# Feed forward of a decoder layer: quantised values rescaled once in float32, the halves of x split after its transposition, h multiplied in float32

### What does this kernel compute?

```python
def fp4_quant_dequant(x):                       # blocks of 16 along the last dim
    xb = x.reshape(shape[:-1] + (shape[-1] // 16, 16))
    scale = jnp.maximum(jnp.max(jnp.abs(xb), axis=-1, keepdims=True) / 6.0, 1e-12)
    idx = jnp.searchsorted(_MID, jnp.abs(xb / scale))
    return (_GRID[idx] * jnp.sign(xb / scale) * scale).reshape(shape)

def fp4_linear(x, w):
    return jnp.einsum('bsk,nk->bsn', fp4_quant_dequant(x), fp4_quant_dequant(w))

gate = fp4_linear(x, w_gate)                    # w_gate, w_up: 704 x 256
y = fp4_linear(x, w_up)
h = jax.nn.silu(gate) * y
x = _layernorm(x + fp4_linear(h, w_down))       # w_down: 256 x 704
```

### Which lines change?

A quantised value is multiplied by its whole scale once, in float32, and the split into halves moves or goes. For x, one transposition in float32 fills half a PSUM bank; ScalarE copies it out as float32r (the high half), and VectorE subtracts that copy from PSUM (the low half, `split_xt`), after `hidden` in its order. For gate and up weights the same is done bank by bank (`split_banks`). h and the down weights are no longer split: six transpositions for twelve, and one float32 matmul per chunk for three float32r ones. The splitting of scales is removed (for x a copy of the scales remains). The semaphores are renumbered to suit.

```diff
-def split_scales(nc, dve, sem, value, t, s_hi, s_lo, blocks):
-    s = t["s"][:, 0:blocks]
-    nc.vector.tensor_scalar(s_hi.bitcast(I32), s.bitcast(I32), -(1 << 14), None, ALU.bitwise_and).then_inc(sem, 1)
-    dve.wait_ge(sem, value)
-    return nc.vector.tensor_tensor(s_lo, s, s_hi, ALU.subtract)
...
-def rescale(nc, dst, q, s_hi, s_lo, blocks):
-    for i, s in enumerate((s_hi, s_lo)):
-        last = nc.gpsimd.tensor_tensor(dst[:, i, :].rearrange("p (n k) -> p n k", k=BLOCK), q.rearrange("p (n k) -> p n k", k=BLOCK),
-                                       s.unsqueeze(2).to_broadcast([P, blocks, BLOCK]), ALU.mult)
-    return last
+def rescale(nc, dst, q, s, blocks):
+    return nc.gpsimd.tensor_tensor(dst.rearrange("p (n k) -> p n k", k=BLOCK), q.rearrange("p (n k) -> p n k", k=BLOCK),
+                                   s.unsqueeze(2).to_broadcast([P, blocks, BLOCK]), ALU.mult)
...
             def transpose_x(n, b):
                 pe.wait_ge(xq_ready, n + 1)
-                for i in range(2):
-                    for c in range(KC):
-                        at = (i * KC + c) * P
-                        last = nc.tensor.transpose(xt_bank[:, at:at + P].bitcast(F32R), xq[:, b, i, c * P:(c + 1) * P], ident_r[:, :])
+                for c in range(KC):
+                    last = nc.tensor.transpose(xt_bank[:, c * P:(c + 1) * P], xq[:, b, c * P:(c + 1) * P], ident[:, :])
...
             def gate_up(n):
-                pe.wait_ge(xt_ready, n + 1)
+                pe.wait_ge(xt_lo_ready, n + 1)
...
-                order = [(i, c) for i in range(2) for c in range(FC - 1)] + [(0, FC - 1), (1, FC - 1)]
-                for at, (i, c) in enumerate(order):
+                for c in range(FC):
                     cols = slice(c * P, min((c + 1) * P, F))
                     rows = cols.stop - cols.start
-                    last = nc.tensor.transpose(h_bank[0:rows, at * P:(at + 1) * P].bitcast(F32R), hq[:, i, cols], ident_r[:, :])
+                    last = nc.tensor.transpose(h_bank[0:rows, c * P:(c + 1) * P], hq[:, cols], ident[:, :])
...
                 for c in range(FC):
                     rows = TAIL if c == FC - 1 else P
-                    hi, lo = (c, FC - 1 + c) if c < FC - 1 else (2 * FC - 2, 2 * FC - 1)
-                    last = split_matmuls(nc, d_bank[:, 0:D], (ht[0:rows, hi, :], ht[0:rows, lo, :]),
-                                         (wd[0:rows, 0, c, :], wd[0:rows, 1, c, :]), c == 0, c == FC - 1)
+                    last = nc.tensor.matmul(d_bank[:, 0:D], ht[0:rows, c, :], wd[0:rows, c, :], start=c == 0, stop=c == FC - 1)
...
             def keep_xt(n):
                 act.wait_ge(xt_done, n + 1)
-                nc.scalar.activation(xt[:, :, :, :].rearrange("p i c t -> p (i c t)"), xt_bank[:, :], ACT.Copy).then_inc(xt_ready, 1)
+                nc.scalar.activation(xt[:, 0, :, :].rearrange("p c t -> p (c t)"), xt_bank[:, 0:D], ACT.Copy).then_inc(xt_hi_ready, 1)
...
             def round_x(group, first):
-                split_scales(nc, dve, qx_link, at + 6, qx, sx[0][:, :], sx[1][:, :], GB * XB)
+                nc.vector.tensor_copy(sx[:, :], qx["s"][:, :])
...
+            def split_xt(n):
+                dve.wait_ge(xt_hi_ready, n + 1)
+                nc.vector.tensor_tensor(xt[:, 1, :, :].rearrange("p c t -> p (c t)"), xt_bank[:, 0:D],
+                                        f32(xt[:, 0, :, :]).rearrange("p c t -> p (c t)"), ALU.subtract).then_inc(xt_lo_ready, 1)
...
             def hidden(n, b):
-                block_scales(nc, dve, qh_link, at + 1, qh, HB).then_inc(h_scales_ready, 1)
-                split_scales(nc, dve, qh_link, at + 4, qh, sh[0][:, b % 2, :], sh[1][:, b % 2, :], HB)
+                block_scales(nc, dve, qh_link, at + 1, scales, HB).then_inc(h_scales_ready, 1)
...
+            def split_banks(i):
+                for j, (blocks, dst, _) in enumerate(piece_banks[i]):
+                    at = banks_before[i] + j
+                    dve.wait_ge(wt_kept, at + 1)
+                    nc.vector.tensor_tensor(dst[1], w_banks[at][:, 0:len(blocks) * P], f32(dst[0]), ALU.subtract).then_inc(wt_split, 1)
+
             for i in range(len(pieces)):
                 scale_piece(i)
                 if i >= 1:
                     round_piece(i - 1)
+                if 2 <= i < GU_PIECES + 2:
+                    split_banks(i - 2)
...
                     hidden(n, b)
+                    if not last_group or b + 1 < GB:
+                        split_xt(n + 1)
```

More of the change, by code:

```diff
@@ L1166, in quant_tiles @@
             return {k: sb(f"{tag}_{k}", [P, n]) for k, n in shapes.items()}
-        ident, ident_r = sb("ident", [P, P]), sb("ident_r", [P, P], F32R)
+        ident = sb("ident", [P, P])
         wgu = sb("wgu", [P, 2, KC, 2 * F], F32R)
-        wd = sb("wd", [P, 2, FC, D], F32R)
+        wd = sb("wd", [P, FC, D])
         w_src = sb("w_src", [P, WT * D])
@@ L1174, in feed_forward @@
         W_SLOTS = 3
-        w_q = sb("w_q", [P, 2, 2, W_COLS], F32R)
+        w_q = sb("w_q", [P, 2, W_COLS])
         qw = [quant_tiles(f"qw{i}", W_COLS // BLOCK) for i in range(W_SLOTS)]
         qx, qh = quant_tiles("qx", GB * XB), quant_tiles("qh", HB)
-        sw = [sb(f"sw_{part}", [P, W_SLOTS, W_COLS // BLOCK]) for part in ("hi", "lo")]
-        sx = [sb(f"sx_{part}", [P, GB * XB]) for part in ("hi", "lo")]
-        sh = [sb(f"sh_{part}", [P, 2, HB]) for part in ("hi", "lo")]
+        sx = sb("sx", [P, GB * XB])
+        sh = sb("sh", [P, 2, HB])
         x_next = sb("x_next", [P, GB, D])
         x_res = sb("x_res", [P, GB, D])
-        xq = sb("xq", [P, GB, 2, D], F32R)
+        xq = sb("xq", [P, GB, D])
         xt = sb("xt", [P, 2, KC, P], F32R)
         silu, h = sb("silu", [P, F]), sb("h", [P, F])
-        hq = sb("hq", [P, 2, F], F32R)
-        ht = sb("ht", [P, 2 * FC, P], F32R)
+        hq = sb("hq", [P, F])
+        ht = sb("ht", [P, FC, P])
         consts = sb("consts", [P, 4, 2])
@@ L1191, in feed_forward @@
         var, rstd, shift, var_h, var_t = (sb(name, [P, 2]) for name in ("var", "rstd", "shift", "var_h", "var_t"))
-        gu_bank, h_bank, xt_bank, d_bank = bank("gu_bank", GU_BANKS), bank("h_bank", 3), bank("xt_bank"), bank("d_bank")
-        w_banks = [b[:, i * BANK:(i + 1) * BANK] for b in (gu_bank, h_bank) for i in range(3)] + [xt_bank[:, :], d_bank[:, :]]
-        const_loaded, ident_ready, consts_filled = sem("const_loaded"), sem("ident_ready"), sem("consts_filled")
+        gu_bank, h_bank, xt_bank, d_bank = bank("gu_bank", GU_BANKS), bank("h_bank", 2), bank("xt_bank"), bank("d_bank")
+        w_banks = [b[:, i * BANK:(i + 1) * BANK] for b, n in ((gu_bank, 3), (h_bank, 2)) for i in range(n)] + [xt_bank[:, :], d_bank[:, :]]
+        const_loaded, consts_filled = sem("const_loaded"), sem("consts_filled")
         x_next_loaded, stored = sem("x_next_loaded"), [sem(f"stored{j}") for j in range(PAIRS)]
@@ L1202, in feed_forward @@
         wq_ready, w_rescaled, wt_done, wt_kept = sem("wq_ready"), sem("w_rescaled"), sem("wt_done"), sem("wt_kept")
+        wt_split = sem("wt_split")
         w_link, w_biased, w_divided, w_magnitude = sem("w_link"), sem("w_biased"), sem("w_divided"), sem("w_magnitude")
         xt_done, gates_done, gu_done, ht_done, down_done = sem("xt_done"), sem("gates_done"), sem("gu_done"), sem("ht_done"), sem("down_done")
-        silu_ready, xt_ready, ht_ready, y_ready = sem("silu_ready"), sem("xt_ready"), sem("ht_ready"), sem("y_ready")
+        silu_ready, xt_hi_ready, ht_ready, y_ready = sem("silu_ready"), sem("xt_hi_ready"), sem("ht_ready"), sem("y_ready")
+        xt_lo_ready = sem("xt_lo_ready")
         h_magnitude, x_magnitude = sem("h_magnitude"), sem("x_magnitude")
@@ L1211, in feed_forward @@
         x_divided, qx_ready, qx_link = sem("x_divided"), sem("qx_ready"), sem("qx_link")
-        y_added, stats_ready, stats_waited, mv_ready, var_ready = (sem(name) for name in (
-            "y_added", "stats_ready", "stats_waited", "mv_ready", "var_ready"))
+        y_added, stats_ready, mv_ready, var_ready = (sem(name) for name in (
+            "y_added", "stats_ready", "mv_ready", "var_ready"))
         h_divided, xq_ready, hq_ready, rstd_ready, root_link = sem("h_divided"), sem("xq_ready"), sem("hq_ready"), sem("rstd_ready"), sem("root_link")
@@ L1222, in feed_forward @@
             pieces.append((w_src, a * D, tiles * D))
-            piece_banks.append([([(i, t * D + c * P) for t in range(tiles)], wgu[:, i, c, a * P:(a + tiles) * P], P)
-                                for i in range(2) for c in range(KC)])
+            piece_banks.append([([t * D + c * P for t in range(tiles)], [wgu[:, i, c, a * P:(a + tiles) * P] for i in range(2)], P)
+                                for c in range(KC)])
         for t in range(KC):
             pieces.append((wd_src, t * F, F))
-            piece_banks.append([([(i, c * P) for c in chunks], wd[0:rows, i, chunks[0]:chunks[-1] + 1, t * P:(t + 1) * P], rows)
```

(60 more changed lines are left out.)

### What did one profiled run look like?

How to read it: one execution, slowest core, us unless ns; L and a number is a source line. 1 busy time by engine, 2 the same in 40 slices (tenths; PEclk the granted TensorE clock), 3 DMA queues, 4 the chain that set the end, 5 groups by cost and what they waited for, 6 DMA issues and landing times. The chain is left out here.

```text
span 2866.8 us, 57282 instructions
## 1 busy us (share of the span) xinstructions
PE 2610.8 (91%) x18884; PEld 2269.5 (79%) x18884; DVE 2026.5 (71%) x4119; ACT 1529.2 (53%) x4824; POOL 1398.3 (49%) x2936
## 2 busy tenths in 40 slices
PE   7999999999999999589999999999993888888887
PEld 6888888888888888578888888888882777777776
DVE  4555555555555555477877777888786899989996
ACT  4555555555555555266766666766672344444443
POOL 1222222333332222355665555666553677777776
PEclk9999999999999999787877877888785899999998
DMA  2000000000000000101111111111101011110110
GB/s 84 16 23 22 22 22 22 22 22 22 22 22 22 22 22 15 61 23 36 33 35 37 37 36 30 37 37 37 37 23 61 19 44 41 39 44 30 44 44 26
DMA packets 94436, 92.37 MB, mean 32 GB/s; under 512 B 7472, under 2 KB 93360, under 8 KB 94384
## 3 DMA queue, kind: packets, MB, share of 16 engines
q1 hardware_dynamic: 94384, 91.71, 10.2%
HBM read 66.52 MB, written 25.17 MB: 32 GB/s over the span
## 5 line engine op out<-in xcount | busy, mean ns | idle before, releaser
L501 POOL TENSOR_TENSOR a_probs<-a_probs,a_rsum 128x512 f32<-128x512 f32 x256 | 266.3, 1040 | 790.4 <-DVE a_rsum L398 790.4
L338 ACT ACTIVATE a_probs<-a_s_bank,a_neg_max 128x128 f32<-128x128 f32 x1024 | 359.4, 376 | 321.8 <-DVE a_neg_max L439 321.8
L439 DVE TENSOR_REDUCE a_neg_max<-a_s_bank 128x4 f32<-128x512 f32 x256 | 164.9, 686 | 269.7 <-PE a_s_bank L235 269.7
L810 ACT ACTIVATE c_probs<-c_s_bank,c_neg_max 128x128 f32<-128x128 f32 x1024 | 278.2, 386 | 129.0 <-DVE c_neg_max L905 129.0
L711 PEld LDWEIGHTS c_m_bank<-c_v,c_pt 128*128 128x128 f32 x2048 | 282.7, 220 | 35.3 <-issue 31.4
L711 PE MATMUL c_m_bank<-c_v,c_pt 128*128 128x17 f32 x2048 | 288.7, 285 | 0.0
L1013 POOL TENSOR_TENSOR c_qk_sin<-c_qk_raw,c_rope_w 128x256 f32<-128x256 f32 x128 | 122.4, 975 | 219.4 <-ACT c_qk_raw L785 219.4
L38 PE MATMUL a_ab_bank<-a_xt_hi,a_w_hi 128*128 128x512 f32 x512 | 216.2, 422 | 4.9 <-DVE a_w_lo L468 4.9
L338 ACT ACTIVATION_READ_ACCUMULATOR a_probs<-a_s_bank,a_neg_max 128x1 f32 x1024 | 220.7, 216 | 0.0
L40 PE MATMUL a_ab_bank<-a_xt_hi,a_w_lo 128*128 128x512 f32 x512 | 202.4, 395 | 0.0
L39 PE MATMUL a_ab_bank<-a_xt_lo,a_w_hi 128*128 128x512 f32 x512 | 199.7, 390 | 0.0
(11 more groups left out here) (224 smaller groups left out, 8172.0 us busy)
## 6 DMA issues: line engine op xcount, KB each, us to landing
a_x_in<-in_x SPq DMA_DIRECT2D x16, 512.0 KB, 4.4
a_x_res<-in_x SPq DMA_DIRECT2D x16, 512.0 KB, 3.6
x<-a_y SPq DMA_DIRECT2D x16, 512.0 KB, 2.9
c_x_in<-x SPq DMA_DIRECT2D x64, 128.0 KB, 2.1
c_ctx_in<-in_ctx SPq DMA_DIRECT2D x64, 128.0 KB, 2.1
c_x_res<-x SPq DMA_DIRECT2D x64, 128.0 KB, 2.1
x<-c_y SPq DMA_DIRECT2D x64, 128.0 KB, 1.7
f_x_next<-x SPq DMA_DIRECT2D x16, 512.0 KB, 4.1
```

The costliest lines, as they stand in the source:

```text
L338: last = nc.scalar.activation(probs[:, s, b, :], s_bank[s][:, b * P:(b + 1) * P], ACT.Exp, bias=neg_max[:, s, b:b + 1], accum_out=rsum[:, ...
L439: nc.vector.tensor_reduce(neg_max[:, s, :], s_bank[s][:, :].rearrange("p (b n) -> p b n", b=GB), AX.X, ALU.max, negate=True).then_inc(max_ ...
L501: nc.gpsimd.tensor_tensor(probs[:, s, :, :], probs[:, s, :, :], rsum[:, s, :].unsqueeze(2).to_broadcast([P, GB, P]), ALU.mult).then_inc(no ...
L810: last = nc.scalar.activation(probs[:, s, w, :], s_bank[s][:, w * P:(w + 1) * P], ACT.Exp, bias=neg_max[:, s, w:w + 1])
```

### What were the times without the change?

| | before |
|---|---|
| time, median of 3 runs | 2874.04 us (2871.15 to 2876.78) |
| the profiled execution's own time | 2868.55 us |
| its span in the trace | 2866.8 us |
| granted TensorE clock, mean of the span | 0.901 |
| busy, share of the span | TensorE 91%, VectorE 71%, ScalarE 53%, GpSimd 49% |
| busy from 2400 to 2600 us (in the feed forward's passes) | VectorE 183.00, TensorE 168.78, GpSimd 149.27, ScalarE 85.64 of 200 us |

### What was expected?

VectorE's order of work was taken to bound a pass, TensorE close behind. A mean of 8.8 us, 0.95 less in 64 passes, gives 61 us, the weights' stage 5: 2874 - 66 is 2808 us, range 2765 to 2850.

### Did it help?

The edit saved 2.8% of the run time.

| | before | after |
|---|---|---|
| median time | 2873.0 us | 2790.72 us (2786.68 to 2807.81) |
| ratio to before, 95% interval | | 0.9723 (0.9682 to 0.9765) |
| span of the profiled execution | 2866.8 us | 2788.2 us |
| start of the weights' stage to the first h | 50.5 us | 45.8 us |
| first h to last h, 63 passes | 613.0 us, 9.73 each | 542.1 us, 8.61 each |

What follows compares the result with a forecast made beforehand.

Steps and rivals of the forecast that it cites:

- VectorE's order of work bounds a pass; 1.0 us less work there: Feed-forward passes: VectorE's order, with GpSimd and ScalarE steps between, bounds a pass; about 1.0 us less work, not all showing.
- One rescaling less on GpSimd, so h is transposed earlier: Feed-forward passes: one GpSimd rescaling of h, 1.39 us, goes, so h is transposed earlier; TensorE also loses six transpositions.
- The clock may fall while TensorE waits: Wait before gate and up keeps TensorE at half clock: pass 10.3 us, total 2909 us; chance of slower 0.06.
- A new chain over the split of x is the floor: 8.0 to 8.5 us: Each pass: h to scales 3.25 us, split 0.4, gate and up 4.2; at least 8.0, or 8.5 where the clock falls.
- Passes with work on x stay near 9 us: Feed-forward passes that hold work on the next x stay near 9 us; the mean was taken as 8.8.
- Six float32 matmuls for eighteen float32r ones cost nothing: Down product on TensorE: the exchange was priced at nothing, since TensorE idles after these matmuls.
- The weights' stage: Stage that prepares the weights: half the rescaling but new subtractions, perhaps 5 us less.

### Why the prediction held, and which of its steps did not

**The main cause.** In the passes, about half of the gain comes from work taken off VectorE and GpSimd together, and most of the rest arrives because TensorE's clock then stays up. With VectorE's split of h's scales alone taken out of the kernel before, it was 25 us faster (ratio 0.9913); with GpSimd's second rescaling of h alone taken out, nothing (0.9995); with both, 37 us (0.9872). With both out and six spare matmuls in every second pass, put where TensorE idled, it was 71 us faster (0.9753), its clock in the passes 1.00 instead of 0.94. The changed kernel is 80 us faster by its ratio (0.9723), and 7 us of its 78.6 us of span lie in the weights' stage and at the end. It reaches a clock of 1.00 without spare matmuls, where the kernel before has 0.93. By the ratios, each with an interval of 12 us to either side, these three make up its passes; by the traced executions they make up 59 of the 71 us. The other 12 lie where TensorE waits for the rescaled x; that GpSimd rescales x once instead of twice is the likely reason, and it was not tested.

**"VectorE's order of work bounds a pass; 1.0 us less work there."** Right for two passes of four. In the first and third passes of a group, taking the scale split out alone shortened the time from h to h from 9.20 to 7.80 us and from 8.92 to 7.73, close to the changed kernel's 7.86 and 7.40. In the second it rose, from 10.32 to 11.90 in the traced execution, the slowest of ten, since TensorE's clock fell in most of them: one such pass took 12.36 us at a mean clock of 0.72, another 10.57 at 1.00. Even at 1.00 it was no shorter than in the kernel before (10.33), so VectorE's work does not bound it. The removed 1.58 us look mostly like a wait, too: 44 elements took 1.40 us beside GpSimd's division, and 64 elements 0.225 us apart from it. That 0.95 us a pass was forecast and 1.12 measured is in part luck: the two removals gave about half, and most of the rest came from the clock, for which the sum held no gain.

**"One rescaling less on GpSimd, so h is transposed earlier."** This was counted as removed but not priced. Alone it is worth nothing; with the scale split out too, 12 us more (25 to 37, with intervals that overlap). A second rescaling put back into the changed kernel cost 16 us (0.9779). The step itself holds: from 2245 to 2750 us TensorE waits 20.2 us for the rescaled h in the kernel before, and with both out the trace lists no such wait.

**"The clock may fall while TensorE waits" as a risk.** The sign was missed. The clock already fell in the kernel before: after a wait of 2.03 us and 1.5 us of work it stood at 0.51 for 6.2 us. The changed kernel recovers this: from 2300 to 2700 us its clock is 1.00, against 0.93. Spare matmuls alone, with nothing removed, made the kernel before 11 us faster (0.9963). The mean over the whole program, 0.901, was read ahead of the prediction, but not in which passes the clock fell.

**"A new chain over the split of x is the floor: 8.0 to 8.5 us."** This step failed in size, and the chain sets only one pass of four. With the split of x left out of the passes the changed kernel was only 4 us faster (0.9709), within the interval: the passes from a group's third h to its fourth fell from 7.40 to 7.07 us, and those from the fourth to the next group's first rose from 9.71 to 10.04. Where the chain does set the pass, it takes 7.38 us: 2.71 from h to the end of its scales (2517.80 to 2520.51), 0.48 to the start of gate and up and 4.19 to the next h. The prediction had 3.25 us for the first part, read in the kernel before, where one operation of it took 0.72 us beside GpSimd's second rescaling of h and takes 0.19 now. With the scale split put back into the changed kernel, ahead of the split of x, gate and up waited 64 us for the latter in 505 us of passes, and 55 us came back.

**"Passes with work on x stay near 9 us."** They are 9.52 and 9.71 us on the mean, where TensorE starts the transposition of x late; the other two are 7.86 and 7.40, not 8.5. Both errors nearly cancel: the mean is 8.61 us where 8.8 was predicted.

**"Six float32 matmuls for eighteen float32r ones cost nothing."** This term was mis-sized: the float32 product takes 2.88 us and the three-matmul form 2.48, and TensorE has no idle time after it in the passes that it bounds. The six transpositions of h that are saved give back about as much, 0.63 us for six against 1.00 for twelve. With the float32r form put into the changed kernel it was 17 us faster by its ratio (0.9663, interval 0.9619 to 0.9707, which overlaps 0.9682 to 0.9765), though in the traced execution, the slowest of five, the clock fell in 7 of 15 passes from a group's last h to the next one's first instead of 2. So float32 costs time on TensorE and may give some back by keeping it busy; the balance is not settled. The Trainium skill, "FP8 and Floating Point Precision", section "TensorE Precision Notes", counts four passes for true float32; by that an estimate for six such products against eighteen single ones is 24 to 18 passes, 1.33 times as long. The traces have 2.88 us to 2.48, or 1.16, and the measurement decides.

**The weights' stage** was put at 5 us and gave 4.7. The end of the program, after the last h, gave 2.3 more and was not forecast.

What stays open: why the changed kernel's clock holds without spare matmuls. Fewer and shorter waits of TensorE (43.9 us from 2245 to 2750 us for rescaled x and the split of x, at most 1.9 each, against 72.1 for rescaled x and h, at most 3.0, before) and the longer float32 product are the candidates; only the second was tried, together with its price.

### What carries over to other kernels?

Price a removal by what the next engine does with the time: here each of two removals gave 25 us and nothing alone, while the mean clock of TensorE in the passes went from 0.93 to 0.90, and the pair gave 37 us, or 71 with TensorE kept busy. Look up the granted clock pass by pass before calling an engine's idle time free; where it falls behind an idle time, spare matmuls put there are a cheap probe. And when an operation is put back to test its worth, look at what now stands behind it in its engine's order.

### What did the runs show of the hardware?

More work made the kernel faster: six matmuls of 512 columns in every second pass, with no use, took 0.4% off the kernel before, where the clock in the passes rose from 0.93 to 0.97, and 1.2% off the kernel with both removals, where it rose from 0.94 to 1.00. A VectorE subtraction on 44 elements that started 0.05 us after GpSimd's division took 1.40 us and ended 0.06 us after it; the same on 64 elements, apart from it, took 0.225 us. A float32 matmul appears in the trace as two records (12 for six products), a float32 transposition as one.
